# The feed-forward weight is scaled and brought to its grid in the steps of the last group

**Profiler page.** One profiled execution on the slowest core, in us unless ns is written; L12 is line 12 of the kernel. 1 busy time (PEld: TensorE's weight loads), 2 busy tenths in 40 slices (PEclk: granted clock), 3 DMA queues, 4 the chain that ended last, 5 costly groups with the idle time before them and its releaser, 6 DMA issues.

```text
span 1756.2 us, 27873 instructions
## 1 busy us (share of the span) xinstructions
PE 1630.4 (93%) x10944; PEld 964.5 (55%) x10944; DVE 1480.3 (84%) x2073; ACT 1121.6 (64%) x1584; POOL 884.7 (50%) x431
## 2 busy tenths in 40 slices
PE   4478899999999999999999999999999999999745
PEld 2245566555665566555665566555665566555422
DVE  5859888888888888888888888888888888899688
ACT  3356676677666776667666776677666776667223
POOL 2114444664456644764456644764456644673353
PEclk8789999999999999999999999999999999999977
DMA  3042122121312222121212222112211221111201
GB/s 110 8 131 68 50 62 66 57 62 32 91 44 68 62 62 61 50 62 42 80 46 67 62 63 60 54 59 58 74 50 52 62 62 54 57 52 48 95 1 48
DMA packets 51466, 104.97 MB, mean 60 GB/s; under 512 B 16264, under 2 KB 19976, under 8 KB 51336
## 3 DMA queue, kind: packets, MB, share of 16 engines
q1 hardware_dynamic: 51336, 103.19, 20.1%
HBM read 97.98 MB, written 4.98 MB: 59 GB/s over the span
## 4 chain that ended last, share of the span: by engine, by line
PE 76%; DVE 14%; issue 4%; ACT 4%; DMA 1%; POOL 0%; SPq 0%; ACTq 0%; DVEq 0%
PE pa L429 19%; PE pa L431 18%; PE pa L430 18%; PE pd L534 6%; PE pb L581 5%; PE pb L611 5%; PE pb L567 2%; PE pc L519 2%; DVE bcT L989 2%; DVE st L1166 2%; DVE xT L989 2%; DVE gl L1118 1%; PE pa L621 1%; DVE hp L1236 1%; DVE acc L959 1%
## 5 line engine op out<-in xcount | busy, mean ns | idle before, releaser
L989 DVE SCALAR_TENSOR_TENSOR xT<-xpad,par,xT 128x1024 f32<-128x1024 f32 x192 | 431.3, 2246 | 6.7 <-ACT xT L767 2.2
L429 PE MATMUL pa<-hs,ws 128*128 128x512 bf16 x1024 | 394.0, 385 | 7.8 <-ACT bcT L744 7.7
L431 PE MATMUL pa<-hs,ws 128*128 128x512 bf16 x1024 | 393.4, 384 | 0.0
L430 PE MATMUL pa<-hs,ws 128*128 128x512 bf16 x1024 | 393.3, 384 | 0.0
L1379 POOL TENSOR_TENSOR yt<-yt,eb 128x896 f32<-128x896 f32 x64 | 133.5, 2086 | 444.7 <-DVE eb L1039 444.7
L1384 POOL TENSOR_TENSOR ys<-yt,ys 128x1024 bf16<-128x1024 f32 x64 | 150.0, 2344 | 208.9 <-ACT ys L790 208.8
L1118 DVE TENSOR_TENSOR gl<-pc,cbm 128x512 f32<-128x512 f32 x256 | 171.8, 683 | 45.2 <-ACT pc L811 45.2
L429 PE MATMUL pa<-wo,ys 128*128 128x512 bf16 x512 | 197.0, 385 | 12.0 <-DVE accg L1051 4.1
L848 ACT ACTIVATE zT<-pa 128x512 f32<-128x512 f32 x128 | 76.1, 598 | 201.1 <-PE pa L431 201.0
L1356 POOL TENSOR_TENSOR ws<-raw,ws 128x1024 bf16<-128x1024 f32 x65 | 143.4, 2206 | 118.4 <-ACT ws L733 118.4
L430 PE MATMUL pa<-wo,ys 128*128 128x512 bf16 x512 | 196.2, 383 | 0.0
(11 more groups left out here) (168 smaller groups left out, 2974.5 us busy)
## 6 DMA issues: line engine op xcount, KB each, us to landing
raw<-in_w_sets SPq DMA_DIRECT2D x65, 512.0 KB, 3.6
eb<-ecs_dram SPq DMA_DIRECT2D x128, 256.0 KB, 4.1
rawo<-in_wo_w SPq DMA_DIRECT2D x64, 256.0 KB, 3.5
bcraw<-in_bc_w SPq DMA_DIRECT2D x16, 256.0 KB, 2.7
accg<-in_hT SPq DMA_DIRECT2D x2, 1024.0 KB, 6.3
csl<-cs_dram SPq DMA_DIRECT2D x128, 6.0 KB
csr<-cs_dram SPq DMA_DIRECT2D x128, 6.0 KB
hs<-in_hidden SPq DMA_DIRECT2D x1, 2048.0 KB, 11.7
```

The lines of the kernel that those rows point to most:

```text
L429: pe.matmul(out, lhi, rhi, start=start, stop=False)
L430: pe.matmul(out, lhi, rlo, start=False, stop=False)
L431: return pe.matmul(out, llo, rhi, start=False, stop=stop)
L989: dve.scalar_tensor_tensor(dst, xpad[:, i:i + L], taps[:, i:i + 1], dst, ALU.mult, ALU.add).then_inc(ev_sem, 1)
```

**Starting point.**

| | before |
|---|---|
| median of 3 runs | 1757.23 us (1756.82 to 1760.71) |
| profiled execution, its own time | 1757.98 us |
| profiled execution, span | 1756.2 us |
| TensorE busy | 1630.4 us (93%) |
| VectorE busy | 1480.3 us (84%) |
| ScalarE busy | 1121.6 us (64%) |
| GpSimd busy | 884.7 us (50%) |
| chain that ended last | PE 76%, DVE 14%, issue 4%, ACT 4% |

**Computes.**

```python
zxbcdt = hidden_states @ in_proj_w.T          # 1024 x 512 tokens, DIN = 8192, G = 8 groups
conv = conv1d_depthwise(xBC, conv_w, 4 taps); xBC = silu(conv + conv_b)
...                                           # chunked state-space scan: Y_diag + Y_off + D * x
y = y * silu(gate)
y = group_rms_norm(y, 8 groups) * norm_w
x = layernorm(x + y @ out_proj_w.T)
# feed-forward: both sides to the grid 0, .5, 1, 1.5, 2, 3, 4, 6 (and negatives)
def quant_per_group(w):                       # w: 512 x 512, groups of 128 along a row
    scale = max(abs(w_group)) / 6
    return nearest_grid(w / scale) * scale
def quant_per_token(x):
    x = clip(x, -3, 3); scale = max(abs(x)) / 6
    return nearest_grid(x / scale) * scale
x = layernorm(x + quant_per_token(x) @ quant_per_group(weight).T + bias)
```

**Patch.** The weight is loaded in four transfers in the second step of the last group, into `bcT` and `bT`. VectorE takes the maxima and scales at the end of the third step, and one tile of the grid at the end of each of the last four steps, with `cnext` as scratch. GpSimd scales two tiles in each of the fourth and fifth steps, and multiplies back one tile in each of the sixth to eighth and one in the tail. The tail's load, maxima, scales and grid go. The scales move from `hp` to a small tensor `wsm`.

```diff
-        fw = ws[:].rearrange("p a b c n -> p (a b c n)").bitcast(F32).rearrange("p (o n) -> p o n", o=4)
-        fwx = xT[:].rearrange("p a t -> p (a t)").rearrange("p (o n) -> p o n", o=4)
+        fw = [bcT[:, 0:HID], bcT[:, HID:], bT[:, 0:HID], bT[:, HID:]]
...
 # SyncE, step
+                if last and v == 1:
+                    sp.wait_ge(xtr.sem, xtr.at(n - 1))
+                    sp.wait_ge(bc_ready, 2 * G)
+                    for o in range(4):
+                        sp.dma_start(fw[o], a["ffn_w"][o * P:(o + 1) * P, :]).then_inc(fw_in, 16)
 # SyncE, after
-                sp.dma_start(fw, a["ffn_w"].rearrange("(c p) n -> p c n", p=P)).then_inc(fw_in, 16)
...
 # VectorE
+            def weight_scales():
+                def link(m, at):
+                    m.then_inc(w_chain, 1)
+                    dve.wait_ge(w_chain, at)
+                dve.wait_ge(fw_in, 16 * 4)
+                for i, t in enumerate((bcT, bT)):
+                    m = dve.tensor_reduce(wmax[:, 8 * i:8 * i + 8], t[:].rearrange("p (q i) -> p q i", i=P),
+                                          AX_X, ALU.max, apply_absolute_value=True)
+                link(m, 1)
+                link(dve.tensor_scalar(wscale, wmax, 3.0e38, 1.0 / 6.0, ALU.min, ALU.mult), 2)
+                link(dve.tensor_scalar(wneg, wscale, -1.0, None, ALU.mult), 3)
+                link(dve.tensor_scalar(winv, wscale, 1e-37, None, ALU.max), 4)
+                dve.reciprocal(winv, winv).then_inc(fw_scale, 1)
+            def weight_grid(o):
+                E, N, x = cnext[:, 0:HID], cnext[:, HID:], fw[o]
+                done = [4 + 4 * o]
+                def link(m):
+                    done[0] += 1
+                    m.then_inc(w_chain, 1)
+                    dve.wait_ge(w_chain, done[0])
+                dve.wait_ge(fw_scaled, o + 1)
+                dve.wait_ge(ct_ready, G)
+                if o:
+                    dve.wait_ge(fw_grid, o)
+                link(dve.tensor_scalar(E.bitcast(I32), x.bitcast(I32), 0x7F800000, None, ALU.bitwise_and))
+                link(dve.tensor_scalar(E, E, 1.0, None, ALU.max))
+                link(dve.scalar_tensor_tensor(N, E, -2.0 ** -23, x, ALU.mult, ALU.add))
+                link(dve.scalar_tensor_tensor(N, E, GRID_MAGIC, N, ALU.mult, ALU.add))
+                dve.scalar_tensor_tensor(x, E, GRID_MAGIC, N, ALU.mult, ALU.subtract).then_inc(fw_grid, 1)
...
 # VectorE, step (end)
+                if last and v == 2:
+                    weight_scales()
+                if last and v >= 4:
+                    weight_grid(v - 4)
 # VectorE, after
-                dve.wait_ge(fw_in, 16)
-                link(dve.tensor_reduce(wmax, fw.rearrange("p o n -> p (o n)").rearrange(
-                    "p (q i) -> p q i", i=P), AX_X, ALU.max, apply_absolute_value=True))
-                scales(wmax, 3.0e38, wscale, winv, wneg).then_inc(fw_scale, 1)
...
                 join_halves(0, 0, count("o"))
                 join_halves(1, 1, count("o"))
-                weight_grid(0, 1)
                 var_take(count("var"))
...
                     stat1(tile - 2)
-                    if tile == 2:
-                        weight_grid(2, 3)
...
 # GpSimd, step (end); by_scale multiplies fw[o] in place
+                if last and v in (3, 4):
+                    if v == 3:
+                        pool.wait_ge(fw_scale, 1)
+                    for o in range(2 * (v - 3), 2 * (v - 3) + 2):
+                        by_scale(o, winv, fw_scaled)
+                if last and v >= 5:
+                    weight_quant(v - 5)        # waits for fw_grid, then by_scale(o, wneg, fw_quant)
 # GpSimd, after
-                pool.wait_ge(fw_scale, 1)
-                for o in range(4):
-                    by_scale(fwx[:, o], fw[:, o], winv[:, 4 * o:4 * o + 4], fw_scaled)
+                weight_quant(3)
...
                     pool.tensor_tensor(acc[:, c], acc[:, c], hid[:, c], ALU.add).then_inc(res_sum, 1)
-                    if c < 4:
-                        pool.wait_ge(fw_grid, c + 1)
-                        by_scale(fw[:, c], fwx[:, c], wneg[:, 4 * c:4 * c + 4], fw_quant)
```

More of the change, by code:

```diff
@@ L43 @@
 ROOT_STEPS = 10
+GRID_MAGIC = 1.5 * 2.0 ** 22
 SPLIT_LATER = (3, 5)
@@ L139, in build @@
         sq = sb("sq", [P, L])
+        wsm = sb("wsm", [P, 4, 16])
         yt = sb("yt", [P, L])
@@ L204, in build @@
         fw_in, hid_in, fbias_in = sem("fw_in"), sem("hid_in"), sem("fbias_in")
+        w_chain = sem("w_chain")
         fw_scale, fw_scaled, fw_grid, fw_quant = (sem("fw_scale"), sem("fw_scaled"), sem("fw_grid"),
@@ L243, in build @@
         amax, fscale, finv, fneg = (cols[:, a:a + 8] for a in (192, 200, 208, 216))
-        wmax, wscale, winv, wneg = (cols[:, a:a + 16] for a in (256, 272, 288, 304))
+        wmax, wscale, winv, wneg = (wsm[:, i] for i in range(4))
         def half(t, h):
@@ L647, in after @@
                     for o in range(4):
-                        m = pe.transpose(pc[k % 2][:, o * P:(o + 1) * P], fw[:, o, k * P:(k + 1) * P],
+                        m = pe.transpose(pc[k % 2][:, o * P:(o + 1) * P], fw[o][:, k * P:(k + 1) * P],
                                          identf[:])
@@ L1197, in to_grid @@
                 def to_grid(tiles, done, src, out):
-                    magic = 1.5 * 2.0 ** 22
+                    magic = GRID_MAGIC
                     for i in range(5):
@@ L1394, in gate_sum, with by_scale, weight_quant @@
                     pool.tensor_tensor(ssq[:], ssq[:], sq[:], ALU.add).then_inc(y_ssq.sem, 1)
+            def by_scale(o, columns, done):
+                pool.tensor_tensor(fw[o].rearrange("p (q i) -> p q i", i=P),
+                                   fw[o].rearrange("p (q i) -> p q i", i=P),
+                                   columns[:, 4 * o:4 * o + 4].unsqueeze(2).broadcast_to([P, 4, P]),
+                                   ALU.mult).then_inc(done, 1)
+            def weight_quant(o):
+                pool.wait_ge(fw_grid, o + 1)
+                by_scale(o, wneg, fw_quant)
             def step(g, v, prologue=False, first=False, last=False):
```

**Effect.** New time over old: 1.0036, so close to no change.

| | before | after |
|---|---|---|
| median | 1758.46 us (12 runs, 1756.82 to 1760.71) | 1765.30 us (12 runs, 1761.32 to 1768.38) |
| ratio to before, 95% interval | 1 | 1.0036 (1.0025 to 1.0046) |
| profiled execution, span | 1756.2 us | 1761.8 us |
| VectorE busy | 1480.3 us | 1479.4 us |
| TensorE busy | 1630.4 us | 1626.0 us |

What follows compares the result with a forecast made beforehand. The prediction took TensorE to bound the last group's steps, VectorE close behind, and VectorE the tail. A 12 us tail gain less 11 us added in the steps gave 1756 us as likeliest, range 1748 to 1763 us.

Steps and rivals of the forecast that it cites:

- The gain in the tail, 12 us: Tail: removing two pairs of tiles takes 11.5 us off the path; with some TensorE clock back, 12 us gained.
- Which place is critical: Last group: TensorE is busy without a break; only at the last turn does the chain run through VectorE's `gate_diag` and `decay_off`.
- The slack, 0.7 to 1.7 us per step: Last group's steps: room taken to absorb part of the work added to VectorE, so that 10 us together gets through.
- The size of one grid, 2.5 to 2.8 us: Steps: each grid is half a tail pair, about 2.5 us, or nearer 2.8 us as each operation waits for the last.
- GpSimd's share, 1 us: Steps: GpSimd's eight multiplications slow VectorE while they run; much falls in waits, so 1 us is added.
- TensorE's clock in the steps: Last group's steps: no loss was put down; the prediction only said some clock may come back with the shorter tail.
- scales: After the third step: reduction of 2.3 us and four short operations, about 3 us, of which 1.5 us gets through.
- four grids: Let through after the fifth, sixth, seventh and last step: 2, 2.2, 2.8 and 1.5 us.
- The prediction's own way to the other side: Steps: every added grid and most contention reach TensorE's waits, 17 us against a gain of 11.5 us, giving 1763 us.

**Why the prediction was wrong.**

The main cause: VectorE already had next to no slack in the last group, and the grids stood in its queue on the way to TensorE: behind the scan of states of one step and ahead of `gate_diag` and `decay_off`, the two multiplications at the turn of the steps that TensorE's next transposes wait for. With the four grids left out the changed kernel took 1749.7 us instead of 1765.3 us, so the grids alone cost 15.6 us, more than the 12.2 us that the shorter tail gave.

Point by point:

- *The gain in the tail, 12 us: right.* From the first join of the tail to its last norm scales the changed kernel needs 12.2 us less. Nearly all of it is what the two removed grid pairs had lasted, 5.0 and 6.5 us. TensorE's clock came back with it in part: at 1680 to 1684 us of the changed trace the granted clock was 1.00, where the kernel before had 0.50 at 1664 to 1668 us.
- *Which place is critical: right before the change, and no longer after it.* The prediction read that the chain of waits goes through `gate_diag` and `decay_off` on VectorE at the turn into the last step alone, and so it was in the kernel before. There TensorE waited for `decay_off` at that one turn of the last group, 1.65 us. In the changed kernel it did so at four: 1.94, 4.57, 0.87 and 4.63 us.
- *The slack, 0.7 to 1.7 us per step: the step that failed.* The sum let each grid through only in part, as if VectorE had this much to spare at every turn. The 0.7 us is VectorE's wait of 0.68 us for TensorE at `decay_off`, and of the turns behind which grids were put the kernel before had it at one only, the seventh step's; the 1.7 us stands in no row that the prediction names. VectorE does wait 1.3 to 1.6 us in each of these steps, but for GpSimd, which itself waits for `decay_off`. These are GpSimd's row and then VectorE's, in the sixth step of the kernel before; in the changed kernel VectorE's wait there is 1.29 us again:

```profile
1581.49 2.09 POOL L1379 TENSOR_TENSOR yt<-yt,eb 128x896 f32<-128x896 f32 x1 [2.45 <-DVE eb L1039]
```

```profile
1583.61 1.23 DVE L1046 TENSOR_TENSOR yt<-yt,zT 128x1024 f32<-128x1024 f32 x1 [1.29 <-POOL yt L1379]
```

  The first grid, 5.4 us long, made the next `decay_off` later by 5.4 us. The second, 3.0 us long, made it later by 3.1 us, where 2.2 us were allowed: the 0.68 us were there, but TensorE, late by the first grid, now made VectorE wait 0.75 us ahead of the scan of states, where it had not waited before (VectorE's timeline, before and changed):

```profile
1595.73 0.28 DVE L1160 COPY st<-pb 128x128 f32<-128x128 f32 x1
```

```profile
1603.27 0.29 DVE L1203 COPY st<-pb 128x128 f32<-128x128 f32 x1 [0.75 <-PE pb L588]
```

  The third, 3.0 us long, made it later by 3.4 us, where 2.8 us were allowed; the convolution ahead of it took 6.60 us instead of 6.13 us beside a multiplication of GpSimd that is new there. (In the four traces with this multiplication it took 6.60 to 6.81 us, in the three without 5.95 to 6.14 us.) Only the scales found some room: of their 3.1 us, 1.0 us was won back in the next step, where VectorE had waited 0.70 and 0.17 us for TensorE ahead of two joins.
- *The size of one grid, 2.5 to 2.8 us: too small, most of all for the first.* Alone, one at a time, a grid took 3.0 us, since each operation waits for the one before it: they start 0.46 and 0.73 us apart, in the interleaved pairs of the tail 0.34 and 0.60 us. The first took 5.4 us, against the 2 us that the sum let through. Its rows, then those of the second grid, from VectorE's timeline of the changed kernel:

```profile
1579.11 1.45 DVE L1128 TENSOR_SCALAR cnext<-bcT 128x512 int32<-128x512 int32 x1
1580.59 1.15 DVE L1129 TENSOR_SCALAR cnext<-cnext 128x512 f32<-128x512 f32 x1
1581.77 1.41 DVE L1130 SCALAR_TENSOR_TENSOR cnext<-cnext,bcT 128x512 f32<-128x512 f32 x1
1583.21 0.69 DVE L1131 SCALAR_TENSOR_TENSOR cnext<-cnext 128x512 f32<-128x512 f32 x1
1583.94 0.69 DVE L1132 SCALAR_TENSOR_TENSOR bcT<-cnext 128x512 f32<-128x512 f32 x1
...
1606.53 0.42 DVE L1128 TENSOR_SCALAR cnext<-bcT 128x512 int32<-128x512 int32 x1
1606.99 0.43 DVE L1129 TENSOR_SCALAR cnext<-cnext 128x512 f32<-128x512 f32 x1
1607.45 0.69 DVE L1130 SCALAR_TENSOR_TENSOR cnext<-cnext,bcT 128x512 f32<-128x512 f32 x1
```

  Beside the first three, GpSimd ran its split of a weight and two multiplications:

```profile
1578.14 2.13 POOL L1385 TENSOR_TENSOR ws<-raw,ws 128x1024 bf16<-128x1024 f32 x1
1580.23 2.40 POOL L1427 TENSOR_TENSOR bT<-bT,wsm 128x512 f32<-128x512 f32 x2
```

  The three slow operations start within GpSimd's stretch (1578.14 to 1582.63 us), and the last of them ends 0.55 us after it; the two behind have their usual length. The Trainium skill, "SBUF — State Buffer", section "Who interferes with whom", says that VectorE and GpSimd share a pair of ports, and that, where an instruction of VectorE needs it too, the one that issues first gets the pair for its whole instruction while the other is fully blocked. The trace agrees, with 1.45, 1.15 and 1.41 us in place of 0.42, 0.43 and 0.69.
- *GpSimd's share, 1 us: too small, but not the cause.* With all eight multiplications left out the kernel took 1762.5 us, 2.8 us less than with them and still slower than before. The two intervals overlap, and TensorE's clock differed as well, so the 2.8 us is a rough figure.
- *TensorE's clock in the steps: not in the sum.* TensorE stood still for 2.90 us ahead of the products of 1.80 us at the turn into the eighth step, and for 4.63 us behind them, and its granted clock fell from 1.00 to 0.50, from 2.4 to 1.2 GHz. Four stretches of the changed kernel (columns: us, busy time and count of PE, PEld, DVE, ACT, POOL, then the granted clock, DMA share, GB/s):

```profile
1636.00:1638.00 2.00, 0.00 (x0) 0.00 (x0) 2.00 (x4) 0.00 (x0) 0.00 (x0) 0.70 0.15 40
1638.00:1640.00 2.00, 1.81 (x8) 1.57 (x8) 0.64 (x2) 0.00 (x0) 1.88 (x1) 0.50 0.24 91
1640.00:1642.00 2.00, 2.00 (x13) 0.92 (x13) 1.77 (x2) 1.27 (x3) 0.20 (x1) 0.50 0.21 80
...
1644.00:1646.00 2.00, 2.00 (x11) 0.91 (x10) 0.92 (x2) 1.12 (x2) 0.00 (x0) 1.00 0.00 0
```

  The last scan began at 1654.21 us, 15.75 us later than before, while the `decay_off` ahead of it was 13.2 us later: the step lost 2.55 us on TensorE's side, and VectorE had nothing new to do in it. From its transposes to its state products TensorE took 14.26 us in this step, against 11.70 us before. In the sixth step, behind the wait of 4.57 us, the granted clock was 0.50 too (1590 to 1592 us), and the same way took 13.28 us against 11.67; without these 1.6 us more the scan there would not have had to wait its 0.75 us.

In sum the steps cost 18.7 us (from 0.9 us early to 17.8 us late), not 11, against a gain of 12.2 us:

| | in the sum | measured |
|---|---|---|
| scales | 1.5 us | 2.1 us |
| four grids | 2, 2.2, 2.8, 1.5 us | 5.4, 3.1, 3.4, 2.1 us |
| GpSimd's multiplications | 1 us | within the rows above |
| TensorE's clock in the eighth step | nothing | 2.55 us |

The prediction's own way to the other side, that every grid and most of the contention reach TensorE (17 us against a gain of 11.5 us, 1763 us), is what happened; the 2.55 us of TensorE's clock are in neither of its sums. Two runs show that it is the place that costs. With only two of the grids, both at their new places behind the scans of the last two steps, the kernel took 1755.2 us; with the same two ahead of the last scan, where VectorE had waited 6.7 us for TensorE, 1751.6 us, which is not clear of the 1749.7 us without any grid. All four put ahead of that scan took 18.2 us there and came out at 1762.1 us, since they no longer fit. No run took the clock away alone or the reduction and scales alone; their 2.55 us and 2.1 us are read from the trace.

**What to carry to other kernels.**

An engine that is 84% busy may still pace the kernel, and then much of its idle time is no room: here it was made of waits for GpSimd inside the very chain that TensorE waited for, and such a wait moved along when something was put in front (1.29 us before and after). Before work is moved out of a tail, find a wait that is ended by the engine that bounds the stretch and is longer than the work (here 6.7 us ahead of the last scan), and put it in front of that wait. A wait that one turn shows is not there at every turn, and it can be gone once the other engine is late. Price the moved work by single instructions that wait for each other (3.0 us a grid here, not 2.5), beside what GpSimd will be doing then.

**What the runs showed of the hardware.**

An operation of VectorE can take nearly six times its length beside one of GpSimd: 2.46 us in place of 0.43 us, started 0.36 us after GpSimd's sum of squares and ended 0.29 us after it. Behind two waits of TensorE of 2.90 and 4.63 us close to each other its granted clock was 0.50 over 4 us, and behind a wait of 12.94 us the products lasted 3.36 us at 0.50 instead of 1.83 us. Short waits did not always end alike: behind a wait of 1.97 us at the turn into the eighth step the same products lasted 1.80 us at a granted clock of 1.00 in the trace without any grid, and 3.06 us, at 0.50 to 0.58 from 1626 us on, in the trace with two grids ahead of the last scan.
